# Values used eight units behind the scores instead of six, with eight buffers of transposed probabilities

## What was changed

The values of a pair of units are multiplied eight units behind the scores, that is at the same step of the next batch. Each of the eight units has its own `probT` buffer; the four new ones lie in memory that the routed experts' weights take over later. PE's output projection moves from step 6 to step 7, behind the scores of the next batch, and ACT's copy of the attention output, ahead of it, from step 4 to step 6. Behind the last batch four pairs of values are left instead of three.

```diff
-V_LAG = 6
+V_LAG = 8
+        own = [sb(f"own{c}", [P, gu_w + d_w]) for c in range(NG)]
-        probT = [carve(HU * P, K).rearrange("k (h n) -> k h n", h=HU) for s in range(4)]
+        probT = [(carve(HU * P, K) if s < 4 else own[s % 4][0:K, 0:HU * P]).rearrange("k (h n) -> k h n", h=HU) for s in range(UB)]
...
-                                       vz[s][:, c * HC + h, :], probT[(k + h // HU) % 4][:, h % HU, :],
+                                       vz[s][:, c * HC + h, :], probT[k + h // HU][:, h % HU, :],
...
-                    if k % 2 == 0 and (k >= V_LAG or n != 0):
-                        attend_pair(*unit_at(q, s, k - V_LAG), n != 0)
+                    if k % 2 == 0 and n != 0:
+                        attend_pair(*unit_at(q, s, k - V_LAG), n != 1)
...
-                    if k == 6 and n != 0:
+                    if k == 7 and n != 0:
                         project_out(pq, pp, last)
...
-            for k in range(UB, UB + NE):
+            for k in range(UB, UB + V_LAG):
                 if k % 2 == 0:
                     attend_pair(q7, 1, k - V_LAG, True)
                 if k - T_LAG < UB:
                     transpose_prob(q7, 1, k - T_LAG, True)
-                router(k - UB)
+                if k - UB < NE:
+                    router(k - UB)
...
-                    act.wait_ge(pv_done, UB // 2 * b + (k // 2 - 1))
-                act.activation(probT[k % 4][:, :, :].rearrange("p h n -> p (h n)"), ps[0:K, bank_pt[k % 2], :],
+                    act.wait_ge(pv_done, UB // 2 * (b - 1) + (k // 2 + 1))
+                act.activation(probT[k][:, :, :].rearrange("p h n -> p (h n)"), ps[0:K, bank_pt[k % 2], :],
...
-                        read_probT(*unit_at(q, s, k - T_LAG), n != 0 or k >= T_LAG + 4)
+                        read_probT(*unit_at(q, s, k - T_LAG), n not in (0, 1) or (n == 1 and k >= T_LAG))
...
-                    if k == 4 and n != 0:
+                    if k == 6 and n != 0:
                         read_attT(pq, pp)
```

More of the change, by code:

```diff
@@ L186, in xattn_moe @@
         hT = [sb(f"hT{s}", [P, FC, S]) for s in range(2)]
-        own = [sb(f"own{c}", [P, gu_w + d_w]) for c in range(NG)]
         w_egu = [own[c][:, 0:gu_w] for c in range(NG)] + [arena[:, c * gu_w:(c + 1) * gu_w] for c in range(NG)]
```

## What the kernel has to compute

```python
x = x + attention(layernorm(x), ctx, mask)            # softmax(q k^T / 4, masked) v, then Wo
h = layernorm(x)                                      # 2048 tokens
e = argmax(h @ w_router.T); s = sigmoid(logit[e])     # top 1 of 16
x = x + (silu(h @ w_gate.T) * (h @ w_up.T)) @ w_down.T    # shared, 512 hidden
      + swiglu_e(s * h)                               # routed, 512 hidden
```

## Where the time went without the edit

| what | value |
|---|---|
| time, median of 3 runs | 447.25 us |
| the profiled execution | 447.81 us, its span 446.1 us |
| PE busy | 374.2 us (84%) |
| DVE, ACT busy | 197.4 us, 198.7 us |
| PE busy, 40 to 70 us / 70 to 100 us | 23.41 / 25.16 of 30 us, granted clock 0.90 / 0.91 |
| PE busy, 100 to 130 us / 130 to 160 us | 27.71 / 27.59 of 30 us, granted clock 1.00 / 1.00 |
| DVE, ACT busy, 100 to 130 us | 20.65 us, 20.65 us |

### Its profile

The page is one execution under the profiler, slowest core; times in us unless marked ns, Lnnn a source line. Parts: engine busy times, 40 slices in busy tenths (PEclk is TensorE's granted clock), DMA queues, the critical chain, the costliest instruction groups (busy, mean ns, idle before and its releaser), DMA issues.

```text
span 446.1 us, 9880 instructions
## 1 busy us (share of the span) xinstructions
PE 374.2 (84%) x3100; PEld 240.2 (54%) x3100; DVE 197.4 (44%) x569; ACT 198.7 (45%) x734; POOL 115.6 (26%) x197
## 2 busy tenths in 40 slices
PE   2759685989899798998997899839997999999671
PEld 2446463668678576685887787313443344444221
DVE  3675766593965958657533852100111011111010
ACT  1376957767675684757723210312323222332110
POOL 5321212030310202200001011153455345545221
PEclk9986988899999999998999899988999899999887
DMA  8311001010010000000000689994347677211870
GB/s 253 121 39 35 5 1 39 1 41 1 8 56 24 0 0 24 0 25 0 2 25 1 189 319 417 410 378 166 102 146 269 226 278 246 88 42 56 313 282 19
DMA packets 20339, 51.78 MB, mean 116 GB/s; under 512 B 5051, under 2 KB 12237, under 8 KB 17360
## 3 DMA queue, kind: packets, MB, share of 16 engines
q1 hardware_dynamic: 16048, 44.13, 27.5%
q0 software_dynamic: 2880, 6.31, 4.4%
q10 hardware_dynamic: 1376, 0.95, 0.7%
HBM read 137.34 MB, written 6.82 MB: 323 GB/s over the span
## 4 chain that ended last, share of the span: by engine, by line
PE 34%; issue 28%; POOL 14%; DVE 14%; ACT 6%; DMA 1%; POOLq 1%; DVEq 0%; ACTq 0%
PE ps L603 7%; POOL xs L458 5%; POOL attT L466 4%; PE ps L530 4%; PE ps L609 4%; PE ps L555 4%; PE ps L584 4%; ACT arena L859 3%; PE ps L545 3%; DVE arena L1065 3%; PE ps L570 2%; POOL pool_carrier L447 2%; DVE arena L1052 2%; POOL out L473 2%; PE ps L692 2%
## 5 line engine op out<-in xcount | busy, mean ns | idle before, releaser
L859 ACT ACTIVATE arena<-arena,negtop 128x77 f32<-128x77 f32 x256 | 88.4, 351 | 20.4 <-DVE negtop L1057 20.3
L1275 DVE TENSOR_TENSOR act_g<-act_g,ps 128x512 f32<-128x512 f32 x20 | 13.8, 688 | 117.7 <-PE ps L787 117.7
L787 PE MATMUL ps<-own,qT 128*32 128x512 f32 x320 | 41.7, 668 | 14.5 <-DMA own<-w_experts_gu 13.2
L859 ACT ACTIVATION_READ_ACCUMULATOR arena<-arena,negtop 128x1 f32 x256 | 49.0, 191 | 0.0
L868 ACT ACTIVATE arena<-ps 77x512 f32<-77x512 f32 x64 | 37.3, 583 | 25.6 <-PE ps L555 25.6
L603 PE MATMUL ps<-xn2T,w_gu 128*128 (+1 forms) x160 | 39.9, 393 | 6.9 <-ACT xn2T L873 6.9
L555 PE MATMUL ps<-ident,arena 128*77 128x128 f32 x256 | 41.6, 290 | 0.0
L1052 DVE TENSOR_TENSOR arena<-ps,arena 128x308 f32<-128x308 f32 x64 | 30.2, 473 | 25.3 <-PE ps L545 25.0
L787 PE MATMUL ps<-arena,qT 128*32 128x512 f32 x320 | 38.1, 619 | 3.1 <-DMA arena<-w_experts_gu 2.9
L447 POOL TENSOR_TENSOR pool_carrier<-neghalf 1x1 f32<-1x1 f32 x60 | 11.0, 183 | 106.9 <-DVE qT L1282 61.4
L603 PEld LDWEIGHTS ps<-xn2T,w_gu 128*128 128x128 f32 x160 | 28.9, 190 | 16.6 <-issue 10.8
(11 more groups left out here) (138 smaller groups left out, 606.1 us busy)
## 6 DMA issues: line engine op xcount, KB each, us to landing
own<-w_experts_gu SPq DMA_DIRECT2D x40, 1024.0 KB
arena<-w_experts_gu SPq DMA_DIRECT2D x40, 1024.0 KB
own<-w_experts_d SPq DMA_DIRECT2D x40, 512.0 KB
arena<-w_experts_d SPq DMA_DIRECT2D x40, 512.0 KB
rows<-xn SPq DMA_DIRECT2D x4, 514.0 KB, 6.4
arena<-x SPq DMA_DIRECT2D x8, 256.0 KB, 2.9
base<-x SPq DMA_DIRECT2D x5, 256.0 KB
arena<-w_qkvoT SPq DMA_DIRECT2D x4, 256.0 KB, 5.2
```

The lines of the kernel that those rows point to most:

```text
L787: mm = pe.matmul(ps[c * TS:(c + 1) * TS, bank, 0:FF], xsT[:, k, c * TS:(c + 1) * TS], w_egu[a * NG + c][:, col:col + FF], start=(k == 0), ...
L859: ins = act.activation(prob[k][:, h, :], prob[k][:, h, :], ACT.Exp, bias=negtop[k][:, h:h + 1], accum_out=den[k][:, h:h + 1])
```

## On the chip

Faster: a run takes 2.4% less time than it did.

The changed kernel takes 435.42 us (median of 10 runs, 430.95 to 437.8) against 447.43 us before (median of 10 runs, 441.72 to 451.17): a ratio of 0.9756, with a 95% interval of 0.9703 to 0.9809. The medians are of all runs, 12.0 us apart; the ratio goes by the fast runs alone, those within 1.5% of the kernel's fastest, and comes to 10.9 us. That the kernel is faster is clear of the noise; that it is so by over 2% is not settled. The profiled execution took 435.55 us, its span is 433.8 us against 446.1 us.

The account below looks back on a forecast made before the run. Until the routed experts begin, PE was taken to bound the kernel, with only its idle time and the scores, DVE, ACT, PE loop able to shrink. Savings of 9 + 6 - 1 = 14 us off 447.25 gave 433.5 us, range 427 to 441.

Parts of the forecast that it names:

- the loop scores, DVE, ACT, PE: Ahead of the routed experts: this loop's length and PE's idle time can shrink, while PE's work stays the same.
- the 14 us: Whole kernel: total saving forecast, 9 + 6 - 1 for new waits, off 447.25 us.
- 9 us to the three batches without the shared layer: Batches without the shared layer: no wait for ACT's copy, projection behind the scores; some 3 us saved at each boundary.
- three boundaries of the same kind: Batches without the shared layer: of 4.6 us the transposes stay, some 3 us saved at each of three boundaries.
- The prediction gave 6 us: Later batches: projection (1.73 us) leaves the path ahead of scores; PE's step 1 waits for ACT, 1.4 us each, nearly go.
- The waits for DVE I leave as they are: Attention stage: PE's waits for DVE, 6.5 us ahead of the scores, stay unchanged because PE gets there sooner too.
- 1 for new waits: Attention stage: 1 us taken off the saving for waits that the change newly creates.
- only moved a pair of values behind the last batch: Behind the last batch: a fourth pair of values is done there, moved and not added.
- The way to the other side: Step 1, seven batches: DVE waits for the later projection, 1.73 us each, 12 us longer; slower by over 2%: chance 0.02.

## Looking back

### Why the prediction was right

Forecast were 433.5 us and 14 us less than before; measured were 435.42 us and 12.0 us less. The mechanism holds: PE waits less, and the loop scores, DVE, ACT, PE is shorter. That the total came so close is in part luck, as the sum below the table shows.

The main cause is the place of the output projection on PE: with it alone moved behind the next batch's scores the kernel took 438.36 us against 447.43 us, 9.1 of the 12.0 us. With the lag alone lengthened, the projection left in step 6 ahead of the next batch's scores, it took 443.52 us, about 4 to 5 us less. As times of the kernel these two are not far enough apart to rank them (ratios to the kernel before of 0.985, 0.9748 to 0.9953, and of 0.9879, 0.9799 to 0.9959). The lengths of the batches in the profiles rank them: over batches 0 to 7 the projection alone gains 11.95 us and the lag alone 5.92 us, and the two together nearly add up to the 18.51 us of the whole change. The eight buffers are no cause: the whole change with four took 433.14 us.

| stretch (one profiled execution each) | before | both | projection alone | lag alone |
|---|---|---|---|---|
| start up to batch 0, us | 17.13 | 18.83 | 19.80 | 16.09 |
| batches 0 to 2 (without the shared layer), us | 68.33 | 57.50 | 64.08 | 60.67 |
| batches 3 to 6, us | 114.47 | 109.72 | 109.69 | 116.16 |
| batch 7, up to the router's first product, us | 26.35 | 23.42 | 23.43 | 26.40 |
| router's first product to the count of tokens, us | 20.10 | 23.67 | 20.10 | 20.79 |
| count of tokens to the end, us | 199.72 | 200.66 | 199.00 | 201.99 |

So the batches gave 18.5 us where 14 us were forecast. 13.2 us of that are idle time of PE (28.69 to 15.49 us over batches 0 to 7), near the 14 us; the other 5.3 us are busy time (180.46 to 175.15 us), for the most part clock, which the forecast did not have. Nor did it have the 6.2 us that were lost ahead of the batches and behind them. These two nearly cancel, and that is the luck.

**The first batches.** The prediction gave 9 us to the three batches without the shared layer: values that no longer wait for ACT's copy, and the projection off the path to the next scores. They gave 10.8 us. Both parts act: 4.3 us with the projection alone (0.8 of it in batch 0, which holds no projection), 7.7 us with the lag alone (0.65 us of it is a pair of values that is done behind the last batch instead). The forecast took three boundaries of the same kind, some 3 us each; at the first there is no projection that could leave the path, and the three batches gave 3.25, 2.69 and 4.89 us. What the prediction read off the chain of waits can be seen at the end of batch 2. Before, PE's timeline goes from the wait for ACT's copy through values, transposes, projection and transposes to the scores:

```profile
78.67 0.84 PE L570 MATMUL ps<-arena 77*32 77x128 f32 x16 [3.29 <-ACT arena L868]
79.44 1.14 PE L555 MATMUL ps<-ident,arena 128*77 128x128 f32 x4
80.37 2.89 PE L584 MATMUL ps<-arena,attT 128*128 128x256 f32 x8
83.10 0.60 PE L555 MATMUL ps<-ident,arena 128*77 128x128 f32 x4
83.63 0.79 PE L545 MATMUL ps<-arena,qT 64*128 64x308 f32 x4
```

After, the wait for a copy stands ahead of the transposes, and the scores follow 0.56 us later instead of 4.96:

```profile
70.14 0.63 PE L555 MATMUL ps<-ident,arena 128*77 128x128 f32 x4 [1.74 <-ACT arena L869]
70.70 1.21 PE L545 MATMUL ps<-arena,qT 64*128 64x308 f32 x4
72.38 2.95 PE L584 MATMUL ps<-arena,attT 128*128 128x256 f32 x8 [0.46 <-ACT attT L855]
```

What the prediction left out is the clock. PE's idle time in these batches fell from 17.20 to 11.77 us, by 5.4 us and not by 9. Busy PE time in them fell from 51.13 us (14.10 + 18.42 + 18.61) to 45.73 us (12.75 + 15.94 + 17.04), half of the 10.8 us, while the number of matmuls fell only from 385 to 371. The granted clock rose from 0.83, 0.86 and 0.86 to 0.91, 1.00 and 0.91. A mean below 1.00 is made of stretches at the full level and stretches at half speed (1.2 of 2.4 GHz): eight matmuls of the output projection in batch 1 took 3.29 us before, at a granted clock of 0.55, not long behind a wait of 2.78 us; after the change they took 1.99 us at a granted clock of 1.00. The Trainium skill, "TensorE: Matmul & The Clock Gate", section "HAM oscillation — how this bites in real kernels", tells of waits for DMA after which the next matmuls start at the slower clock. These batches agree in part: here the waits were for ACT's copies, and behind that of 3.29 us the values took 0.84 us instead of 0.64, but behind that of 2.78 us the values (0.64 us) and the transposes (0.66 us) still ran at full speed and the projection was the first to be slow.

**The later batches.** The prediction gave 6 us: the projection no longer ahead of the scores, DVE and ACT starting sooner, and PE's wait ahead of the shared layer nearly gone. That wait fell from 6.9 to 0.9 us, and batches 3 to 6 shrank by 4.75 us in all, batch 7 by 2.9 us. The projection alone does this, within 0.03 us (109.69 and 23.43 us, against 109.72 and 23.42); the lag alone does none of it. PE is then busy 26.85 of 27.53 us in batch 4: little is left there. In batch 7 part of the gain is the clock again (0.94 before, 1.00 after; busy PE time 23.40 and 22.10 us).

**The terms that were mis-sized.** "The waits for DVE I leave as they are" was wrong: PE's waits ahead of the scores shrank from 6.5 to 2.9 us, as DVE had the scores sooner (over the whole span its waits for them fell from 25.0 to 14.4 us). "1 for new waits" was too little: 5.3 us arose ahead of the transposes, 1.3 ahead of the projection and 1.1 ahead of the shared layer's last product. The longer lag in part only moved PE's wait for ACT's copies from the values to the transposes, where it came out shorter. The first error is 3.6 us to the good, the second 6.7 us to the bad.

**What was lost outside the batches.** The forecast only moved a pair of values behind the last batch and put nothing else there. Behind the last batch, from the router's first product to the count of tokens, the changed kernel took 23.67 us, the kernel before 20.10 us; 0.6 us of that is the pair of values that came over from batch 7, and the rest is clock. The chain of the kernel after:

```profile
218.44 1.85 PE ps L692 x8
220.28 3.60 PE ps L584 x8
```

and of the kernel with the lag alone, which has the same work there:

```profile
228.25 1.06 PE ps L692 x8
229.31 1.91 PE ps L584 x8
```

The same router products (L692) and projection (L584) take 1.85 and 3.60 us in the one, 1.06 and 1.91 us in the other. The start up to batch 0 took 1.7 us more and the stretch from the count of tokens to the end 0.9 us more; both lie within what the profiles of the other kernels show (16.09 to 19.80 us, and 198.5 to 202.0 us), and nothing shows that the change is their cause.

**The way to the other side**, the later projection making DVE wait in each batch, for 459 us, did not come about. At two of the boundaries DVE comes to add the projection's result 2.7 us after its end (104.96 and 102.3 us) and 0.4 us after it (75.71 and 75.3 us; that projection took 2.95 us at a granted clock of 0.65). DVE's only waits for it are 0.28 us at the end of batch 7 and, for the last projection of all, 11.91 us (8.2 us before), in which the lower clock has its part.

### What to carry to other kernels

On an engine that runs its list in order, put work that nobody waits for soon (here the output projection, 1.7 us of matmuls) directly behind the instruction that starts the other engines, not ahead of it: it then fills the time in which they answer, and the next loop begins sooner. A longer lag helps only where the wait it removes is on the path and does not come up again at the next instruction that needs the same engine. Before buying buffers for a longer lag, see whether the list order already frees the old ones: here four did what eight did.

### What was not expected of the hardware

The granted clock fell to half speed in a stretch in which PE hardly idled. The window from the router's first product on, after the change:

```profile
209.47:230.80 21.33, 20.64 (x162) 18.09 (x160) 4.44 (x18) 5.69 (x10) 1.88 (x4) 0.84 0.01 1
```

PE was busy 20.64 of 21.33 us, with a granted clock of 0.84; it had run at 1.00 through batches 3 to 7 and, busy all the time, up to 217 us, and from 218 to 224 us, busy all the time again, the granted clock was 0.50. What PE did ahead of the fall was the last values and transposes and the router's products of 16 columns. The kernel with the lag alone, the projection left in step 6, has the same list there and kept the clock up in its one profile (0.96 over the stretch to the count); the difference was 2.9 us (23.67 less 20.79). With the projection first in step 7 the clock fell in the same place (23.61 us), and with four buffers too (26.84 us); in the two profiles with the lag of six, the kernel before and the one with the projection alone, it did not (20.10 us each). So the fall may belong to the longer lag, which leaves one more pair of values there, but six single profiles, one of them an exception, do not show it. Why it fell in three and not in the fourth stays open.
